# A GAT gather unit of five neighbouring rank slots, and ScalarE's index copies ahead of its exponential

### What is the reference?

```python
h = (x_flat @ W_gat).reshape(M, HEADS, NUM_EXPERTS)       # 4 heads, 4 experts
a_src = (h * att_src).sum(-1); a_dst = (h * att_dst).sum(-1)
e = leaky_relu(a_src[src] + a_dst[dst], negative_slope=0.2)
e_max = segment_max(e, dst)
ee = exp(e - e_max[dst])
denom = segment_sum(ee, dst)
msg = h[src] * (ee / (denom[dst] + 1e-16))[:, :, None]
agg = segment_sum(msg, dst)                                # 131072 edges and the self loops
...                                                        # layer norm, mean of heads, top 2 experts, softmax
out = out + g[..., None] * (gelu(x @ W1[ei] + b1[ei]) @ W2[ei] + b2[ei])   # 4 experts, hidden 512
```

### What does the change do?

A unit becomes one edge of each of five neighbouring rank slots (a set); 50 slots, the last one empty, make ten sets. A half has two units (ten gathers, as before), an iteration four. A set has as many units as its fullest slot has edges. The table of indices is laid out round by round, so that the five indices of a unit lie side by side. VectorE's maximum over the two edges of a unit and its sum over them go away, and each slot of a unit has its own rescaling. On ScalarE the index copies wait for the rows of their unit and stand ahead of the exponential. The new constants, the core of the plan and the loop bodies:

```diff
-CHUNK = 2
-CHUNK_BITS = 1
-GAT_RING = 10
+SET = 5
+SETS = SLOTS // SET
+GAT_RING = 4
 PAIRS = (W - 1) // 2
 AHEAD_PAIRS, TURNS = 2, 3
 LOOPS = (PAIRS - AHEAD_PAIRS) // 2
-CHUNKS = 896
+UNITS_MAX = 384
+NO_UNIT = ROUNDS * SLOTS
...
-        t["idx"], t["lists"] = sb("idx" + tag, [P, SLOTS, ROUNDS]), tile_lists[0:1, :].bitcast(I32)
+        t["idx"], t["lists"] = sb("idx" + tag, [P, ROUNDS + 1, SLOTS]), tile_lists[0:1, 0:2 * UNITS_MAX].bitcast(I32)
...
-        link(dve.tensor_scalar(most[:, :], most[:, :], float(ROUNDS), float(CHUNK - 1), ALU.min, ALU.add))
-        link(dve.tensor_copy(nch_i[:, :], most[:, :]))
-        link(dve.tensor_scalar(nch_i[:, :], nch_i[:, :], CHUNK_BITS, None, ALU.logical_shift_right))
-        link(dve.tensor_copy(nch[:, :], nch_i[:, :]))
+        link(dve.tensor_reduce(nch[:, :], most[:, :].rearrange("p (g k) -> p g k", k=SET), AX.X, ALU.max))
+        link(dve.tensor_scalar(nch[:, :], nch[:, :], float(ROUNDS), None, ALU.min))
         link(dve.tensor_copy(sc[0][:, :], nch[:, :]))
         a, b = sc
         d = 1
-        while d < W:
+        while d < SETS:
             link(dve.tensor_copy(b[:, 0:d], a[:, 0:d]),
-                 dve.tensor_tensor(b[:, d:W], a[:, d:W], a[:, 0:W - d], ALU.add))
+                 dve.tensor_tensor(b[:, d:SETS], a[:, d:SETS], a[:, 0:SETS - d], ALU.add))
             a, b = b, a
             d *= 2
-        for c in range(CHUNKS // P):
+        for c in range(UNITS_MAX // P):
             link(dve.tensor_scalar(b[:, :], a[:, :], q_id[:, c:c + 1], 0.0, ALU.is_le, ALU.add,
                                    accum_out=slot_f[:, c:c + 1]))
             link(dve.scalar_tensor_tensor(b[:, :], a[:, :], q_id[:, c:c + 1], nch[:, :], ALU.is_le, ALU.mult,
                                           accum_out=off_f[:, c:c + 1]))
...
     def indices_vector(dve, link, t):
 
-        link(dve.tensor_tensor(t["idx"][:, 0:W, :], iota[:, 0:ROUNDS].unsqueeze(1).to_broadcast([P, W, ROUNDS]),
+        by_slot = t["idx"][:, 0:ROUNDS, 0:W].rearrange("p r s -> p s r")
+        link(dve.tensor_tensor(by_slot, iota[:, 0:ROUNDS].unsqueeze(1).to_broadcast([P, W, ROUNDS]),
                                t["left"][:, :].unsqueeze(2).to_broadcast([P, W, ROUNDS]), ALU.is_lt))
         dve.wait_ge(t["src_got"], 16 * W)
-        link(dve.scalar_tensor_tensor(raw[:, :, :], raw[:, :, :], -float(ZERO_ROW), t["idx"][:, 0:W, :], ALU.add, ALU.mult))
-        link(dve.tensor_scalar(t["idx"][:, 0:W, :], raw[:, :, :], float(ZERO_ROW), None, ALU.add),
-             dve.memset(t["idx"][:, W:SLOTS, :], float(ZERO_ROW)))
+        link(dve.scalar_tensor_tensor(raw[:, :, :], raw[:, :, :], -float(ZERO_ROW), by_slot, ALU.add, ALU.mult))
+        link(dve.tensor_scalar(by_slot, raw[:, :, :], float(ZERO_ROW), None, ALU.add),
+             dve.memset(t["idx"][:, 0:ROUNDS, W:SLOTS], float(ZERO_ROW)), dve.memset(t["idx"][:, ROUNDS, :], float(ZERO_ROW)))
...
     def stage_indices(act, t, it, c, after, stage, staged, per):
 
-        at = it * per + (CHUNKS + after * per + c)
+        at = it * per + (UNITS_MAX + after * per + c)
         off = act.value_load(t["lists"][0:1, ds(at, 1)] if not isinstance(at, int) else t["lists"][0:1, at:at + 1],
-                             min_val=0, max_val=W * ROUNDS)
-        act.activation(stage[:, c, :], flat(t["idx"][:, :, :])[:, ds(off, CHUNK)], ACT.Copy).then_inc(staged, 1)
+                             min_val=0, max_val=NO_UNIT)
+        act.activation(stage[:, c, :], flat(t["idx"][:, :, :])[:, ds(off, SET)], ACT.Copy).then_inc(staged, 1)
 
...
-        e = sb("a_e", [P, GAT_RING, CHUNK + 1, HEADS])
-        high, top_of = (sb(n, [P, GAT_RING, HEADS]) for n in ("a_high", "a_top"))
-        pr, part = sb("a_pr", [P, HALF, CHUNK, GATV]), sb("a_part", [P, HALF, GATV])
+        rows = sb("a_rows", [P, GAT_RING, SET, GATW])
+        stage = sb("a_stage", [P, GAT_RING, SET], I32)
+        e = sb("a_e", [P, 2, GAT_RING, SET * HEADS])
+        top_of = sb("a_top", [P, GAT_RING, SET * HEADS])
+        pr = sb("a_pr", [P, HALF, SET * HEADS, EXPERTS + 1])
         free, staged, landed, step, exp_in, exp_out = (gat_body[n] for n in
                                                        ("free", "staged", "landed", "step", "exp_in", "exp_out"))
-        PER_HALF = 7 * HALF + 4
+        PER_HALF = 6 * HALF + 3
 
         def gather_half(pool, it, h):
             pool.wait_ge(free[h], it + 1)
             pool.wait_ge(staged[h], it * HALF + HALF)
             pool.nop(nofuse=True)
             for q in range(h * HALF, (h + 1) * HALF):
-                for r in range(CHUNK):
+                for r in range(SET):
                     pool.indirect_dma_start(rows[:, q, r, :], None, tab_gat,
                                             row_index(stage[:, q, :], r)).then_inc(landed[q], 16)
 
         def exp_half(act, it, h):
 
             qs = slice(h * HALF, (h + 1) * HALF)
+            for q in range(h * HALF, (h + 1) * HALF):
+                act.wait_ge(landed[q], it * (16 * SET) + 16 * SET)
+                stage_indices(act, ta, it, q, 1, stage, staged[h], GAT_RING)
             act.wait_ge(exp_in, it * 2 + (h + 1))
-            act.activation(e[:, qs, :, :], e[:, qs, :, :], ACT.Exp).then_inc(exp_out, 1)
-            for q in range(h * HALF, (h + 1) * HALF):
-                stage_indices(act, ta, it, q, 1, stage, staged[h], GAT_RING)
+            act.activation(e[:, :, qs, :], e[:, :, qs, :], ACT.Exp).then_inc(exp_out, 1)
 
         def attend_half(dve, it, h):
             n = [0]
@@ -1431,34 +1436,29 @@
             qs = slice(q0, q0 + HALF)
             at = [slot_of(dve, ta, it, q, GAT_RING) for q in range(q0, q0 + HALF)]
             for q in range(q0, q0 + HALF):
-                dve.wait_ge(landed[q], it * (16 * CHUNK) + 16 * CHUNK)
-                dve.tensor_tensor(e[:, q, 0:CHUNK, :], rows[:, q, :, GATV:GATV + HEADS],
-                                  own[:, ds(at[q - q0], 1), GATV + HEADS:GATW].to_broadcast([P, CHUNK, HEADS]),
-                                  ALU.add).then_inc(step, 1)
+                dve.wait_ge(landed[q], it * (16 * SET) + 16 * SET)
+                dve.tensor_tensor(e[:, 0, q, :].rearrange("p (s h) -> p s h", h=HEADS), rows[:, q, :, GATV:GATV + HEADS],
+                                  own[:, ds(at[q - q0], SET), GATV + HEADS:GATW], ALU.add).then_inc(step, 1)
                 n[0] += 1
             dve.wait_ge(step, it * (2 * PER_HALF) + (h * PER_HALF + n[0]))
-            link(dve.scalar_tensor_tensor(e[:, qs, 0:CHUNK, :], e[:, qs, 0:CHUNK, :], 0.2, e[:, qs, 0:CHUNK, :],
-                                          ALU.mult, ALU.max))
-            link(dve.tensor_reduce(high[:, qs, :], e[:, qs, 0:CHUNK, :].rearrange("p q r h -> p q h r"), AX.X, ALU.max))
+            link(dve.scalar_tensor_tensor(e[:, 0, qs, :], e[:, 0, qs, :], 0.2, e[:, 0, qs, :], ALU.mult, ALU.max))
             for q in range(q0, q0 + HALF):
-                m = flat(top_score[:, ds(at[q - q0], 1), :])
-                link(dve.tensor_tensor(e[:, q, CHUNK, :], m, m, ALU.max), dve.tensor_tensor(top_of[:, q, :], high[:, q, :], m, ALU.max))
+                m = flat(top_score[:, ds(at[q - q0], SET), :])
+                link(dve.tensor_tensor(e[:, 1, q, :], m, m, ALU.max), dve.tensor_tensor(top_of[:, q, :], e[:, 0, q, :], m, ALU.max))
                 link(dve.tensor_tensor(m, top_of[:, q, :], top_of[:, q, :], ALU.max))
-            link(dve.tensor_tensor(e[:, qs, :, :], e[:, qs, :, :],
-                                   top_of[:, qs, :].unsqueeze(2).to_broadcast([P, HALF, CHUNK + 1, HEADS]), ALU.subtract))
+            link(dve.tensor_tensor(e[:, :, qs, :], e[:, :, qs, :],
+                                   top_of[:, qs, :].unsqueeze(1).to_broadcast([P, 2, HALF, SET * HEADS]), ALU.subtract))
             dve.sem_inc(exp_in, 1)
             dve.wait_ge(exp_out, it * 2 + (h + 1))
+            link(dve.tensor_tensor(pr[:, :, :, :].rearrange("p q (s h) v -> p (q s) h v", h=HEADS),
+                                   rows[:, qs, :, 0:GATV].rearrange("p q s (h v) -> p (q s) h v", h=HEADS),
+                                   e[:, 0, qs, :].rearrange("p q (s h) -> p (q s) h", h=HEADS).unsqueeze(3)
+                                   .to_broadcast([P, HALF * SET, HEADS, EXPERTS + 1]), ALU.mult))
+            dve.sem_inc(free[h], 1)
             for c in range(HALF):
-                link(dve.tensor_tensor(pr[:, c, :, :].rearrange("p r (h v) -> p r h v", h=HEADS),
-                                       rows[:, q0 + c, :, 0:GATV].rearrange("p r (h v) -> p r h v", h=HEADS),
-                                       e[:, q0 + c, 0:CHUNK, :].unsqueeze(3).to_broadcast([P, CHUNK, HEADS, EXPERTS + 1]),
-                                       ALU.mult))
-            dve.sem_inc(free[h], 1)
-            link(dve.tensor_reduce(part[:, :, :], pr[:, :, :, :].rearrange("p c r v -> p c v r"), AX.X, ALU.add))
-            for c in range(HALF):
```

(54 more changed lines are left out.)

### What did one profiled run look like?

How to read it: one execution, slowest core, us unless ns; L and a number is a source line. 1 busy time by engine, 2 the same in 40 slices (tenths; PEclk the granted TensorE clock), 3 DMA queues, 4 the chain that set the end, 5 groups by cost and what they waited for, 6 DMA issues and landing times. The chain is left out here.

```text
span 2950.3 us, 31178 instructions
## 1 busy us (share of the span) xinstructions
PE 1749.1 (59%) x6320; PEld 1299.8 (44%) x6320; DVE 1604.9 (54%) x5096; ACT 1052.2 (36%) x2607; POOL 1738.6 (59%) x1790
## 2 busy tenths in 40 slices
PE   0400278887777612477777757877777777784007
PEld 0100255554444401255544646665666666663006
DVE  8998526666997684133000145555555555554466
ACT  7600044443333301145543233444444344442106
POOL 1001537777777777777777476666666666665400
PEclk9999989997555755699875788888888888887558
DMA  3003243333334862433333111111111111111427
GB/s 102 0 7 112 86 145 102 102 102 114 98 99 118 269 183 38 136 102 99 104 105 104 40 26 39 25 39 39 37 27 39 39 25 39 39 35 27 48 102 301
DMA packets 104384, 243.03 MB, mean 82 GB/s; under 512 B 34867, under 2 KB 53789, under 8 KB 101154
## 3 DMA queue, kind: packets, MB, share of 16 engines
q0 software_dynamic: 71824, 134.98, 19.6%
q1 hardware_dynamic: 31394, 100.09, 9.4%
q10 hardware_dynamic: 1008, 6.42, 0.5%
HBM read 176.44 MB, written 61.78 MB: 81 GB/s over the span
## 5 line engine op out<-in xcount | busy, mean ns | idle before, releaser
L1410 POOL DMA_INDIRECT a_rows<-tab_gat,a_stage x740 | 699.1, 945 | 363.4 <-issue 228.1
L1204 POOL DMA_INDIRECT row_buf<-tab_gnn,tile_lists x557 | 554.5, 996 | 211.9 <-issue 187.6
L1382 PE MATMUL sum_ps<-row_buf,Dr 128*128 128x256 f32 x1114 | 426.2, 517 | 330.0 <-DMA row_buf<-tab_gnn,tile_lists 328.9
L1600 PE MATMUL yp<-room 128*128 128x256 f32 x1568 | 455.9, 459 | 247.8 <-ACT room L1623 247.8
L1600 PEld LDWEIGHTS yp<-room 128*128 128x128 f32 x1568 | 363.7, 236 | 336.2 <-ACT room L1623 240.0
L1382 PEld LDWEIGHTS sum_ps<-row_buf,Dr 128*128 128x128 f32 x1114 | 251.2, 249 | 476.6 <-DMA row_buf<-tab_gnn,tile_lists 267.4
L1241 ACT ACTIVATE Dr<-cst,tile_lists 128x128 f32<-128x128 f32 x833 | 254.3, 387 | 544.7 <-PE sum_ps L1382 539.9
L1590 PE MATMUL hid<-XT,room 128*128 (+2 forms) x1600 | 353.9, 377 | 8.7 <-PEq L1049 8.7
L1204 POOL DMA_INDIRECT room<-tab_gnn,tile_lists x276 | 276.3, 1001 | 84.1 <-issue 73.4
L1590 PEld LDWEIGHTS hid<-XT,room 128*128 128x128 f32 x1600 | 301.5, 191 | 49.4 <-issue 8.8
L1382 PE MATMUL sum_ps<-room,Dr 128*128 128x256 f32 x552 | 210.4, 515 | 94.3 <-DMA room<-tab_gnn,tile_lists 87.2
(11 more groups left out here) (310 smaller groups left out, 2422.5 us busy)
## 6 DMA issues: line engine op xcount, KB each, us to landing
y_rest<-y_sb SPq DMA_DIRECT2D x24, 1024.0 KB
XT<-y_rest SPq DMA_DIRECT2D x34, 512.0 KB, 11.7
src_rowsa<-room SPq DMA_DIRECT2D x32, 512.0 KB
a_rows<-tab_gat,a_stage POOLq DMA_INDIRECT x740, 2.4
row_buf<-tab_gnn,tile_lists POOLq DMA_INDIRECT x557, 2.8
room<-y_rest SPq DMA_DIRECT2D x14, 512.0 KB, 14.5
tab_gnn<-hb ACTq DMA_DIRECT2D x7, 896.0 KB, 3.6
X<-in_x SPq DMA_DIRECT2D x7, 784.0 KB, 17.4
```

What stands on the lines that cost most here:

```text
L1204: pool.indirect_dma_start(rows[t % ROWS], None, tab_gnn, row_index(idx_i, t)).then_inc(landed[t % ROWS // 2], 16)
L1382: pe.matmul(ps[w % 3], Dr[:, t % (2 * BATCH_D), :], rows[t % ROWS], start=(j == 0), stop=(j == TPW - 1)).then_inc(summed, 1)
L1410: pool.indirect_dma_start(rows[:, q, r, :], None, tab_gat, row_index(stage[:, q, :], r)).then_inc(landed[q], 16)
L1600: mm = pe.matmul(yp[e_][:, v, :], hh[:, e_, k, v * P:(v + 1) * P], w2_sb[:, e_, k, :], start=(k == 0), stop=(k == FT - 1))
```

### What were the times without the change?

| | before |
|---|---|
| median of 3 runs | 2954.47 us (2953.43 to 2956.37) |
| profiled execution | 2952.13 us, span 2950.3 us |
| TensorE matmul busy | 1749.1 us, 59% |
| VectorE busy | 1604.9 us, 54% |
| ScalarE busy | 1052.2 us, 36% |
| GpSimd busy | 1738.6 us, 59% |
| mean granted TensorE clock | 0.808 |

### What happened to the run time?

Faster: a run takes 2.3% less time than it did.

| | before | after |
|---|---|---|
| median | 2953.95 us (2953.29 to 2956.37, 4 runs) | 2885.07 us (2884.92 to 2891.32, 4 runs) |
| profiled execution | 2952.13 us, span 2950.3 us | 2891.32 us, span 2889.1 us |
| VectorE busy, instructions | 1604.9 us, 5096 | 1360.2 us, 3364 |
| GpSimd busy | 1738.6 us | 1789.4 us |
| granted TensorE clock | 0.808 | 0.816 |

The ratio is 0.9771, 95% interval 0.9759 to 0.9783: 68.9 us faster, near the 71 us of the prediction. The profiled execution of after is the longest of its four. Its extra 6 us lie ahead of the change: the experts' first matmul starts at 1655.6 us in it, at 1649.5 us before.

A forecast was written before the change was run, and what follows sets the result against it. The prediction took GpSimd's gather issue to bound the kernel in part, 925 us of 1061 us, and summed 2954 - 135 + 50 + 20 - 6 = 2883 us. It predicted 2885 us, between 2855 and 2930 us.

The forecast's parts named there:

- the index copies cost the 134.7 us: Gathers' waits on ScalarE's index copies: two copies per half ahead of the exponential would remove nearly all of 134.7 us.
- VectorE's chain lost more than half of its instructions: VectorE's chain per half in the attention loop: loses more than half of its instructions; no time of its own given.
- The added gathers, 50 us: GpSimd's gather issue: units of five slots raise 740 gathers to 780, 40 x 1.25 = 50 us more.
- The estimate of 39 iterations and 780 gathers: Attention loop: ten set maxima together 155 units, so 39 iterations of 20 gathers, 780, where there were 37 iterations.
- The 20 us for new stalls at the experts' work: TensorE at the experts' matmuls: shorter halves fit, but barely, so 20 us were left for new stalls.
- 0.88 was forecast: TensorE's busy share at the experts' matmuls: rises to about 0.88 at 12.5 us per half instead of 14.
- The last half, -6 us: VectorE's chain of the last half: some 6 us shorter.
- The other side: Experts' TensorE, ScalarE, VectorE chain paces first 33 iterations; two more of 25 us give 3004 us; chance slower 0.09.

### Why was the prediction right on the time, and which step of it was wrong?

**The time.** 2885 us was forecast and 2885.07 measured. That it came so close is luck in part, as errors of the sum cancelled: the forecast had 135 us less of waits, and 125.2 went; it had 20 us of new stalls, and there were none; it had 6 us less at the end, and 4.7 more came; the added gathers were 50 us in it and 53.1 measured. The main cause is that VectorE's half of the attention loop, register loads included, fell below the 12.5 us in which GpSimd issues a half's ten gathers. Before, a half took 14.3 us (1061.2 us for 74 of them), and VectorE never waited for rows to land (2.0 us in all); after, a half takes 12.7 us (989.2 us for 78), and VectorE waits 7.0 us in each, so that its own half, with its waits for the exponential and for the experts' products, is 5.7 us. GpSimd's waits fell from 135.3 to 10.1 us.

**The step that was wrong: that the index copies cost the 134.7 us.** The prediction said that two of ScalarE's index copies in place of five, put ahead of the exponential, would free the gathers from 134.7 us of waits. The profile did name the copies, as what ended last. But with the copies put ahead of the exponential in the old kernel the time was 2949.2 against 2953.9 us, and the gathers waited 152.7 us for VectorE to release the buffers instead. With four of VectorE's five register loads taken out of the old kernel, and the copies left where they were, it was 2829.3 us, and the wait on the copies fell to 21.3 us. In the new kernel with the copies put back behind the exponential it was 2890.3 us, which its interval does not set apart from 2885.1. The prediction did say that VectorE's chain lost more than half of its instructions, but gave the gain to the copies; had the diff held the reordering alone, the same reasoning would have forecast some 130 us, and 5 came. The number held because the same change also shortened VectorE's half, which was what GpSimd had waited for all along: that the 135 us had about the right size with the wrong cause is luck.

**What of VectorE's half was saved.** The units of five slots cut the register loads from five to two a half and the vector operations from 39 to 15. With five loads put back into the new kernel the time stayed at 2885.8 us. So the fewer operations suffice, as the fewer loads alone did in the old kernel. Five loads were 3.8 to 4.2 us of a half that no busy time shows; three of them measured 0.8 us each. The Trainium skill, DMA: Bandwidth & Descriptors, section Latency and other measured facts, has about 600 ns as the least time of a tensor_load. The trace does not agree: the 370 TENSOR_LOAD rows of the old kernel's slot numbers have a median of 305 ns and a least time of 298, and the measurement decides. A slot number comes to 0.8 us only with the register instructions around its load.

**The added gathers, 50 us: right for the issue.** The estimate of 39 iterations and 780 gathers held. Busy time and issue together rose by 53.1 us. That is 40 x 1.25 = 50 us, 7 us because a gather took 954 ns on average where it was 945 (what it goes with stands in the last section), less 4 us of shorter gaps. The whole price is higher: with the last 40 gathers left out the new kernel took 2822.2 us, 62.9 less. The other 13 us are late landings and the waits behind them.

**The 20 us for new stalls at the experts' work: there were none.** TensorE was busy 160.2 us in the same 200 us, a share of 0.80 where 0.88 was forecast. The forecast kept the old duration of a matmul; in fact the granted clock rose from 0.85 to 0.90 there, and the second products fell from 459 to 426 ns on average (the first ones stayed at 379 ns). The one wait of GpSimd at the experts' work is old: at its end, while ScalarE is at the last gelus, the gathers waited 14.8 us before and 6.4 after. The rest of the 10.1 us, 3.7, lies behind the experts' work; its main part, one wait of 3.1 us, was gone once the empty edges had rows of their own.

**The last half, -6 us: wrong in sign.** From the last gather's start to the end there are 182.5 us where it was 177.8. The units at the end belong to the fullest slots and to a slot that is always empty, so nearly all partitions have an empty edge there and read the same row of the table. Such units land 8.0 us apart, where they are issued 6.2 us apart, and the last rows are used 16.8 us after their gather's start. With another row for each partition the new kernel took 2872.7 us, the DMA engines were 0.11 busy in place of 0.87 in the same 50 us, and from the last gather to the end there were 169.0 us: the saving on VectorE is there, some 9 us, under 13.5 us of late landings. The old kernel has late landings at its end too, though fewer: its slowest gather landed 8.7 us after its issue, where it is 3.9 us in the new kernel with separate rows. The Trainium skill, DMA: Bandwidth & Descriptors, section Latency and other measured facts, puts an HBM access at 0.2 us on average and at 2 us under high load; no run here measures a single access. What lies behind the slow row is not shown by the runs; they show only that many readers of one row have it, and readers of separate rows have not.

**The other side did not come.** That the experts' chain would hold the 33 iterations at their old pace was the rival. TensorE's last matmul of the experts' first layer starts in the new kernel at 2575.8 us where it was 2687.9, so the chain followed the gathers. Where the chain does hold them is its very end, in the wait of 14.8 and then 6.4 us.

### What carries over to other kernels?

The wait that a profile names is the one that ended last; ask whether the engine behind it was early or late itself, and look for an engine that never waits for its inputs: here VectorE, at 54% busy, with 2.0 us of waits for landings. Add to an engine's busy time what goes on in front of its operations as "issue", register loads above all (the view of their source line shows them), and compare that period with the pace of the other engines. And when work is made coarser, price the padding by where it falls: 40 gathers of mostly empty edges cost 63 us and not 50, since all empty edges read one row.

### What did the runs show of the hardware that was not expected?

- A load of a slot number into a register of VectorE took 0.8 us (three more of them in each half took 2.4 us of its waiting time), as long as four of the small vector operations that it serves (0.16 to 0.20 us each). The TENSOR_LOAD itself is 0.30 us of that.
- Indirect gathers of 128 rows in which nearly all partitions read the same row of device memory came about 1.6 us apart (five in 8.0 us), with the DMA engines 0.81 to 0.90 busy at 9 to 10 GB/s; with separate rows they followed their issue at 1.25 us with 0.11 busy.
- In 45 of the new kernel's 78 halves one gather took 1.02 to 1.13 us in place of 0.94, which is nearly all of the 7 us of slower gathers. It goes by where the gather begins in VectorE's product of 128x200: the 45 are those that began 0.05 to 0.17 us into it, all of them long, and the 18 that began in it earlier or later took 0.94 to 0.98 us. ScalarE loads the gelu's table at the same moment in these rows, but it is not that: with the copies put back behind the exponential the table is loaded 1.3 us later and the gather is as long (the rows below), and in the old kernel 21 gathers that began 0.12 to 0.17 us into a table load took 0.94 or 0.95 us. Why the product does it is not shown.

```profile
2209.02 0.37 DVE L1452 TENSOR_TENSOR a_pr<-a_rows,a_e 128x200 f32<-128x200 f32 x1 [0.39 <-ACT a_e L1421]
2209.08 1.12 POOL L1414 DMA_INDIRECT a_rows<-tab_gat,a_stage  x1 [0.30 <-issue]
...
2210.38 1.28 ACT L1622 ACT_TABLE_LOAD   x1
```
